# Six query copies moved to ScalarE, jobs placed anew, and the transposed probabilities copied between a round's two steps

### What does this kernel compute?

```python
Q, K, V = X @ Wq, X @ Wk, X @ Wv            # 16, 4 and 4 heads of 64
logits = einsum('bthd,bshd->bhts', Q / 8, K)  # K, V repeated 4 times
masked = where(causal & (sink | window), logits, neg)
P = exp(masked - max) ; P = P / sum(P)
Y = einsum('bhts,bshd->bthd', P, V)
x = x + Y @ Wo                               # X was layer-normed
x = x + ffn(layernorm(x))                    # ternary w1, gelu, norm, ternary w2
```

### Which lines change?

The copies of queries 4, 5, 6, 0, 1 and 2 out of PSUM go from VectorE to ScalarE. ScalarE's y_hi and pt copies stand between the exponentials of a round's first and second step, and VectorE takes y_lo ahead of the reciprocals. Jobs change places: O, K jobs come first in most rounds where Q did, and X0 goes from the end of round 3 to the head of round 4. Two of the four token tiles are normalised in round 3 instead of round 2. Since two engines now free the job banks, each bank has its own semaphore.

```diff
-        job_free = sem("job_free")
+        job_free = [sem(f"job_free{i}") for i in range(JOB_BANKS)]
...
-        JOBS_AT = {0: [("Q", 4, 0), ("O", 4, -1), ("V", 2, 0), ("T", 0, 4), ("T", 1, 4), ("T", 2, 4)],
-                   1: [("Q", 5, 0), ("K", 1, 0), ("V", 3, 0), ("T", 3, 4), ("T", 4, 4), ("T", 5, 4)],
-                   2: [("Q", 6, 0), ("O", 5, -1), ("T", 6, 4), ("T", 7, 4)],
-                   3: [("Q", 7, 0), ("O", 6, -1), ("X", 0, 1), ("B", 0, 4)],
-                   4: [("X", 1, 1), ("O", 7, -1), ("O", 0, 0), ("B", 1, 4)],
-                   5: [("Q", 0, 1), ("O", 1, 0), ("B", 2, 4)],
-                   6: [("Q", 1, 1), ("K", 0, 1)],
-                   7: [("S", 0, 3), ("Q", 2, 1), ("O", 2, 0), ("V", 0, 1), ("S", 1, 3)],
+        JOBS_AT = {0: [("O", 4, -1), ("Q", 4, 0), ("V", 2, 0), ("T", 0, 4), ("T", 1, 4), ("T", 2, 4)],
+                   1: [("K", 1, 0), ("Q", 5, 0), ("V", 3, 0), ("T", 3, 4), ("T", 4, 4), ("T", 5, 4)],
+                   2: [("O", 5, -1), ("Q", 6, 0), ("T", 6, 4), ("T", 7, 4)],
+                   3: [("Q", 7, 0), ("O", 6, -1), ("B", 0, 4)],
+                   4: [("X", 0, 1), ("X", 1, 1), ("O", 7, -1), ("O", 0, 0), ("B", 1, 4)],
+                   5: [("O", 1, 0), ("Q", 0, 1), ("B", 2, 4)],
+                   6: [("K", 0, 1), ("Q", 1, 1)],
+                   7: [("S", 0, 3), ("O", 2, 0), ("Q", 2, 1), ("V", 0, 1), ("S", 1, 3)],
                    8: [("Q", 3, 1), ("O", 3, 0), ("V", 1, 1)]}
...
-        LN_ROUNDS, XN_ROUND = {0: (0, 1), 1: (2, 3)}, 2
+        LN_ROUNDS, XN_ROUNDS = {0: (0, 1), 1: (2, 3)}, {2: (0, 1), 3: (2, 3)}
...
-        MOVE_AT = {0: (1, 0, ("Q", 4, 0)), 1: (2, 0, ("Q", 5, 0)), 2: (3, 0, ("V", 3, 0)), 8: (0, 1, ("V", 1, 1))}
+        MOVE_AT = {1: ((1, 0, ("K", 1, 0)), (2, 0, ("K", 1, 0))), 2: ((3, 0, ("V", 3, 0)),), 8: ((0, 1, ("Q", 3, 1)),)}
...
+        ACT_JOBS = [j for j in ORDER if j[0] == "Q" and j[1] not in (3, 7)]
...
+            def query_part(phase, b, job):
+                _, i, _ = job
+                offset = job_offset(phase, job)
+                ps = ps_job[offset % JOB_BANKS]
+                act.wait_ge(job_mm, at(b, JOBS, offset + 1))
+                act.activation(qq[i // REP][:, :, i % REP, :], ps[:, :].rearrange("p (h e) -> p h e", e=2), ACT.Copy,
+                               scale=SCALE).then_inc(job_free[offset % JOB_BANKS], 1)
...
                     for of, batch, job in late_jobs_before(phase, b, d):
                         if job in HI_ORDER:
                             hi_part(of, batch, job)
+                        elif job in ACT_JOBS:
+                            query_part(of, batch, job)
                     if has(phase, 0):
                         exps(b, 2 * d)
-                        exps(b, 2 * d + 1)
                     for job in early_jobs(phase, d):
                         if job in HI_ORDER:
                             hi_part(phase, b, job)
+                        elif job in ACT_JOBS:
+                            query_part(phase, b, job)
                     if has(phase, 0 if d >= 2 else -1):
                         y_hi_part(b, d - 2)
                     if has(phase, 0 if d >= 1 else -1):
                         pt_part(b, d - 1)
+                    if has(phase, 0):
+                        exps(b, 2 * d + 1)
...
                     for job in early_jobs(phase, d):
-                        lo_part(phase, b, job)
+                        if job not in ACT_JOBS:
+                            lo_part(phase, b, job)
+                    if has(phase, 0 if d >= 2 else -1):
+                        y_lo_part(b, d - 2)
                     if has(phase, 0):
                         reciprocals(b, d)
-                    if has(phase, 0 if d >= 2 else -1):
-                        y_lo_part(b, d - 2)
...
-                    if has(phase, 1) and d == XN_ROUND:
-                        for tile in range(NQ):
+                    if has(phase, 1) and d in XN_ROUNDS:
+                        for tile in XN_ROUNDS[d]:
                             normalise(b, tile)
```

More of the change, by code:

```diff
@@ L332, in hi_offset, with bank_free, taken_out, all_taken_out @@
             return n + (HIS if phase == PRE else NEXT_HIS)
+        def bank_free(b, offset):
+            return job_free[offset % JOB_BANKS], at(b, JOBS // JOB_BANKS, offset // JOB_BANKS + 1)
+        def taken_out(b, offset):
+            return job_free[offset % JOB_BANKS], at(b, JOBS // JOB_BANKS, offset // JOB_BANKS + 2)
+        def all_taken_out(eng):
+            for i in range(JOB_BANKS):
+                eng.wait_ge(job_free[i], 1 + (ALL_JOBS - i + JOB_BANKS - 1) // JOB_BANKS)
         def job_done(phase, b, kind, i):
@@ L337, in job_done @@
                 before = {FIRST: PRE, MID: MID, LAST: MID}[phase]
-                return at(b, JOBS, job_offset(before, job) - JOBS + JOB_BANKS + 1)
-            return at(b, JOBS, job_offset(phase, job) + JOB_BANKS + 1)
+                return taken_out(b, job_offset(before, job) - JOBS)
+            return taken_out(b, job_offset(phase, job))
         ALL_JOBS = B * JOBS + LAST_JOBS + DRAIN_JOBS
@@ L409, in move_values @@
             def move_values(phase, b, t, behind):
-                sp.wait_ge(job_free, at(b, JOBS, job_offset(phase, behind) + JOB_BANKS + 1))
+                sp.wait_ge(*taken_out(b, job_offset(phase, behind)))
                 for blk, slot, row, n in pieces(t):
@@ L425, in body @@
                           .then_inc(x_loaded, 16)
-                    if d in MOVE_AT and has(phase, MOVE_AT[d][1]):
-                        t, _, behind = MOVE_AT[d]
-                        move_values(phase, b, t, behind)
+                    for t, when, behind in MOVE_AT.get(d, ()):
+                        if has(phase, when):
+                            move_values(phase, b, t, behind)
                     if phase == LAST and d == 4:
-                        sp.wait_ge(job_free, job_done(phase, b, "Q", 7))
+                        sp.wait_ge(*job_done(phase, b, "Q", 7))
                         sp.dma_start(w_raw1[:, :].rearrange("p (n d) -> p n d", n=KF),
@@ L441, in _ @@
             batch_ring(sp, body)
-            sp.wait_ge(job_free, JOB_BANKS + ALL_JOBS)
+            all_taken_out(sp)
             sp.dma_start(gain2[:, :], ln2_g.partition_broadcast(P)).then_inc(gain_loaded[1], 16)
@@ L484, in lay_out_keys @@
                     if when:
-                        pool.wait_ge(job_free, at(b, JOBS, job_offset(phase, ("K", 0, 1)) + JOB_BANKS + 1))
+                        pool.wait_ge(*taken_out(b, job_offset(phase, ("K", 0, 1))))
                     else:
-                        pool.wait_ge(job_free, job_done(phase, b, "K", 1))
+                        pool.wait_ge(*job_done(phase, b, "K", 1))
                     pool.tensor_tensor(kb[:, 0, :], kt[:, 0:P], ones[:, :], ALU.mult).then_inc(keys_ready, 1)
@@ L660, in dve_gate @@
                 dve.memset(gate[:, 1 + i:2 + i], 0.0)
-            for i, (s, n) in enumerate(((job_free, JOB_BANKS), (score_free, 2), (exp_done, 2), (rec_ready, 1), (norm_done, 2),
+            for i, (s, n) in enumerate((*((x, 1) for x in job_free), (score_free, 2), (exp_done, 2), (rec_ready, 1), (norm_done, 2),
                          (pt_mm, 3), (pt_done, 1), (y_mm, 2), (y_hi_done, 2), (y_free, 1),
@@ L752, in lo_part @@
                     ins = dve.tensor_tensor(row, row, ps[:, 0:D], ALU.add)
-                ins.then_inc(job_free, 1)
+                ins.then_inc(job_free[offset % JOB_BANKS], 1)
             def result_stats(phase, b, job):
-                dve.wait_ge(job_free, at(b, JOBS, job_offset(phase, job) + JOB_BANKS + 1))
+                dve.wait_ge(*taken_out(b, job_offset(phase, job)))
                 tile = bass.ds(at(b, NQ, job[1] - NQ + NQ * job[2]), 1)
@@ L859, in body @@
                     for of, batch, job in late_jobs_before(phase, b, d):
-                        lo_part(of, batch, job)
+                        if job not in ACT_JOBS:
+                            lo_part(of, batch, job)
                     if has(phase, 0):
@@ L877, in body @@
                         build_masks()
-                    if has(phase, 1) and d == XN_ROUND:
-                        for tile in range(NQ):
+                    if has(phase, 1) and d in XN_ROUNDS:
+                        for tile in XN_ROUNDS[d]:
                             normalise(b, tile)
-                    if phase == PRE and d == XN_ROUND:
+                    if phase == PRE and d == 3:
                         weight_lo_part(0)
@@ L956, in _ @@
             batch_ring(dve, body, after_pre, hint=True)
-            dve.wait_ge(job_free, JOB_BANKS + ALL_JOBS)
+            all_taken_out(dve)
             moments_of(NT - NQ, NT)
@@ L982, in scores_of @@
                 if un.k == 0:
-                    pe.wait_ge(job_free, job_done(phase, b, "Q", REP * un.pair + 3))
+                    pe.wait_ge(*job_done(phase, b, "Q", REP * un.pair + 2))
```

(11 more changed lines are left out.)

### What does the profiler show before the change?

How to read it: one execution, slowest core, us unless ns; L and a number is a source line. 1 busy time by engine, 2 the same in 40 slices (tenths; PEclk the granted TensorE clock), 3 DMA queues, 4 the chain that set the end, 5 groups by cost and what they waited for, 6 DMA issues and landing times.

```text
span 684.2 us, 16783 instructions
## 1 busy us (share of the span) xinstructions
PE 624.4 (91%) x4860; PEld 526.2 (77%) x4860; DVE 494.3 (72%) x2304; ACT 472.0 (69%) x1553; POOL 298.5 (44%) x340
## 2 busy tenths in 40 slices
PE   1887998998999999899999989997697999999996
PEld 1666887887888778778878878885575999999995
DVE  5676677768667777776866777576775888888884
ACT  3167766766766775766676767685506999999994
POOL 1143433324244244233334234242504777777774
PEclk9999999999999999999999999997999999999999
DMA  7125010001001001000100100032000000000000
GB/s 192 34 68 163 7 38 18 1 21 31 0 4 42 6 0 35 17 0 14 37 0 1 36 14 0 23 92 102 1 1 31 24 31 23 31 23 31 24 33 31
DMA packets 23600, 21.86 MB, mean 32 GB/s; under 512 B 4928, under 2 KB 22800, under 8 KB 23568
## 3 DMA queue, kind: packets, MB, share of 16 engines
q1 hardware_dynamic: 21664, 18.85, 9.0%
q10 hardware_dynamic: 1904, 2.62, 1.4%
HBM read 10.23 MB, written 4.19 MB: 21 GB/s over the span
## 4 chain that ended last, share of the span: by engine, by line
PE 60%; ACT 17%; DVE 12%; issue 9%; DVEq 1%; DMA 1%; ACTq 0%
ACT probs L583 12%; PE ps_job L972 7%; PE ps_job L974 6%; PE ps_job L973 6%; PE ps_y L1019 6%; PE ps_score L989 5%; PE ps_pt L1000 5%; PE ps_o L1103 4%; PE ps_o L1104 4%; PE ps_z L1103 4%; PE ps_z L1104 4%; PE ps_th L1116 4%; DVE xn L814 2%; ACT y_hi L605 2%; DVE stats L798 2%
## 5 line engine op out<-in xcount | busy, mean ns | idle before, releaser
L583 ACT ACTIVATE probs<-probs,neg_max 120x128 f32<-120x128 f32 (+3 forms) x544 | 206.7, 381 | 162.5 <-DVE neg_max L774 162.5
L505 POOL TENSOR_TENSOR probs<-probs,row_rec 120x512 f32<-120x512 f32 (+1 forms) x144 | 133.7, 949 | 295.4 <-DVE row_rec L785 295.4
L583 ACT ACTIVATION_READ_ACCUMULATOR probs<-probs,neg_max 120x1 f32 (+2 forms) x544 | 101.8, 187 | 0.0
L774 DVE CUSTOM_DVE_ANT_0 probs<-ps_score,mask_block 120x128 f32<-120x128 f32 (+1 forms) x416 | 92.7, 281 | 7.7 <-issue 7.1
L1019 PE MATMUL ps_y<-pt,v_all 128*64 128x240 f32 (+3 forms) x576 | 73.3, 376 | 23.0 <-ACT pt L595 20.2
L529 POOL TENSOR_TENSOR hg<-hid,gain 128x1024 f32<-128x1024 f32 x32 | 77.1, 2409 | 36.8 <-ACT hid L640 36.8
L989 PE MATMUL ps_score<-kb,q 64*120 64x128 f32 (+3 forms) x1088 | 78.8, 283 | 3.3 <-DVE neg_max L774 3.0
L972 PE MATMUL ps_job<-wo_hi,y_hi 128*128 128x256 f32 x256 | 77.2, 301 | 0.0
L989 PEld LDWEIGHTS ps_score<-kb,q 64*120 64x120 f32 (+2 forms) x1088 | 65.2, 182 | 15.3 <-issue 4.2
L1000 PE MATMUL ps_pt<-ident,probs 120*128 120x120 f32 (+3 forms) x544 | 70.2, 272 | 2.6 <-POOL probs L505 2.6
L724 DVE TENSOR_SCALAR q<-ps_job 128x512 f32<-128x512 f32 x64 | 44.4, 693 | 38.6 <-PE ps_job L974 38.6
(11 more groups left out here) (137 smaller groups left out, 1481.2 us busy)
## 6 DMA issues: line engine op xcount, KB each, us to landing
x_all<-in_L_attn_X_dram SPq DMA_DIRECT2D x8, 512.0 KB, 3.5
out_dram<-f_out SPq DMA_DIRECT2D x32, 128.0 KB, 1.7
w_raw<-in_L_ffn_w_dram SPq DMA_DIRECT2D x2, 1024.0 KB, 7.3
v_all<-v_st SPq DMA_DIRECT2D x16, 112.0 KB
st_wq<-in_L_attn_Wq_dram ACTq DMA_DIRECT2D x1, 1024.0 KB, 8.2
st_wo<-in_L_attn_Wo_dram ACTq DMA_DIRECT2D x4, 256.0 KB, 10.6
v_all<-v_st SPq DMA_DIRECT2D x16, 64.0 KB
v_all<-v_all SPq DMA_DIRECT2D x56, 4.0 KB
```

What stands on the lines that cost most here:

```text
L505: pool.tensor_tensor(p, p, row_rec[0:un.rows, un.slot, 0:2 * un.groups].unsqueeze(2) .to_broadcast([un.rows, 2 * un.groups, un.keys]), ALU ...
L583: last = act.activation(p, p, ACT.Exp, scale=-1.0, bias=neg_max[0:un.rows, un.slot, 2 * r + g:2 * r + g + 1], accum_out=row_sum[0:un.rows, ...
L774: last = dve.tensor_tensor_reduce(probs[0:un.rows, u // 2 % 3, un.slot, group, 0:un.keys], ps_score[g][0:un.rows, col:col + un.keys], mask ...
```

### How long did it take before?

| what | before |
|---|---|
| median of 3 runs | 683.19 us (682.56 to 684.79) |
| the profiled execution | 685.99 us, span 684.2 us |
| PE busy | 624.4 us (91%) |
| DVE busy | 494.3 us (72%) |
| ACT busy | 472.0 us (69%) |
| POOL busy | 298.5 us (44%) |
| one batch, 271 to 330 us | PE 57.12, DVE 41.43, ACT 39.26 of 59 us |

### What was predicted before the run?

It took TensorE, nearly without a gap in batches of about 58.8 us, as the bound. New waits and what follows add some 0.9 us a batch, 6 us over seven batches, giving 689 us, range 674 to 699.

### Did it help?

The edit cost 5.4% of the run time.

| kernel | median | range | ratio to before |
|---|---|---|---|
| before | 683.31 us (4 runs) | 682.56 to 684.79 | |
| changed | 721.44 us (4 runs) | 720.78 to 721.78 | 1.0538 (1.0514 to 1.0563) |

A forecast was written before the change was run, and what follows sets the result against it.

The forecast's parts named there:

- both waits go: Attention rounds: bringing the pt copy forward about 1.6 us removes TensorE's waits of 0.35 and 1.53 us before the outputs.
- the loss comes through ScalarE's order: ScalarE's last four exponentials stand behind y_hi and pt (0.55 and 0.95 us), with reciprocals, bookkeeping and next masks behind them.
- so a round of it grows by about 0.4 us net: Chain through exponentials, reciprocals, bookkeeping and next masks: added copies less y_lo and its wait lengthen each round about 0.4 us.
- The credit for y_lo: VectorE's y_lo copy, 0.69 us, and the 0.5 us for which it waited were to leave the round's chain.
- 0.75 us earlier: Following the chain from round 0, masks of round 3 were to come about 0.75 us earlier.
- The waits: TensorE waits about 2.0 us for the last normalised token and 0.25 us in round 3 for probabilities, against 1.88 us before.
- unless the clock falls more often: TensorE's clock: a condition on the 689 us forecast, with no size given for more frequent falls.
- The query copies: Copies of 0.7 us each move from VectorE into ScalarE's wait of about 3 us at a round's start, costing and bringing little.
- The sum: All terms together: some 0.9 us more in a batch, 6 us over seven batches, giving 689 us.

### Why was the prediction wrong?

The main cause of the 38 us is the place of one copy. The copy of the transposed probabilities (pt, 0.95 us on ScalarE) was put ahead of the exponentials of a round's second step. Every round's reciprocals, VectorE's bookkeeping and the next round's masks wait for those exponentials, so the copy's whole length entered a chain that had little slack against TensorE in rounds 1 to 4 of each batch. With this copy alone moved back behind the exponentials, the changed kernel took 675.04 us instead of 721.44; with only ScalarE's and VectorE's order changed, the kernel before took 737.05 us (one run) instead of 685.06. Per batch the copy's place costs 6.0 us (62.36 against 56.37 us from one wait for the normalised tokens to the next): 3.6 us of idle time of TensorE, and 2.4 us of busy time, of which 2.0 us is lower clock. So 3.4 us more of chain in rounds 0 to 3 came out as 6.0 us of time.

Point by point:

- **What bounds the kernel.** The prediction said that TensorE is held up in two rounds of a batch only, by the pt copy, and that both waits go. The first held: they are 1.88 us of the 1.89 us that TensorE idles in a batch of the kernel before. In the changed kernel the long one went, but of the short one 0.25 of 0.35 us is left.
- **That the loss comes through ScalarE's order.** It said that the second four exponentials, now behind y_hi and pt, would push back reciprocals, bookkeeping and the next masks, and that TensorE would then wait for the normalised tokens in round 4 and for the probabilities in round 3. Both waits are there. The mechanism and the direction were right.
- **The step that failed: "so a round of it grows by about 0.4 us net".** It set 1.5 us of added copies against 1.2 us for y_lo and the wait ahead of it, which were to leave the chain; by these terms it is 0.3 us, not 0.4. Measured, a round grows by 1.0 us: from the first mask of round 1 to the first mask of round 4, the new order adds 2.97 us to the kernel before (24.05 against 21.08), and 3.09 us to the rest of the change (22.90 against 19.81). Of that pt is 2.85 us (with pt alone moved back the sum is 20.05) and the whole swap of y_hi and y_lo 0.24 (20.05 against 19.81). The credit for y_lo was too large. Its 0.5 us of waiting was no wait of its own: in the old order VectorE did the reciprocals while ScalarE did y_hi (until 277.38 us), and y_lo (at 277.42 us) followed at once. Two instructions of the kernel before show it:

```profile
276.94 0.17 DVE L783 TENSOR_SCALAR row_rec<-row_sum 128x8 f32<-128x8 f32 x1 [1.30 <-ACT probs L583]
277.15 0.20 DVE L785 RECIPROCAL row_rec<-row_rec 128x8 f32<-128x8 f32 x1
```

  Taking y_lo out of the way saves its own length only, 0.5 to 0.7 us, which about pays for y_hi (0.55 us), and all of pt is left. So the first masks of round 3, counted from those of round 0, came 0.5 us later (21.79 against 21.26 us) and not 0.75 us earlier.
- **The waits.** From the small growth it got a wait of 2.0 us for the tokens and 0.25 us for the probabilities. Measured were 2.63 and 1.33 us, 3.96 against the 1.88 us of before. Part of the former is that the last two tiles took 1.96 us in round 3 to normalise, where half of the 2.61 us for four is 1.3 us. But the split of the normalising is not what costs the time: with all four tiles normalised in round 2 the tokens were there in time, TensorE's next instruction waited 2.29 us for the probabilities instead, and the changed kernel took 725.66 us (one run).
- **Round 0 and the rounds behind 4.** The prediction named no loss there. Round 0 took 6.93 us from masks to masks instead of 6.35, as ScalarE there waited 0.83 us for the transposes ahead of pt, and two later rounds hold TensorE up for 0.19 and 0.15 us.
- **The clock.** The prediction left it open ("unless the clock falls more often"). It did. Taken over the 10 us from the end of the long wait, the granted clock of the changed kernel was below full in five of six batches (it is the third number from the right, behind the busy times of PE, PEld, DVE, ACT and POOL):

```profile
119.40:129.40 10.00, 9.93 (x87) 9.04 (x88) 7.35 (x47) 7.16 (x28) 1.79 (x4) 1.00 0.01 2
180.10:190.10 10.00, 9.95 (x67) 9.22 (x68) 5.90 (x38) 5.22 (x19) 1.79 (x4) 0.69 0.00 0
243.50:253.50 10.00, 9.97 (x78) 9.24 (x79) 6.46 (x44) 6.36 (x25) 1.79 (x4) 0.83 0.00 0
305.70:315.70 10.00, 9.99 (x78) 9.25 (x79) 6.35 (x44) 6.47 (x25) 1.79 (x4) 0.83 0.00 0
367.90:377.90 10.00, 9.99 (x67) 9.25 (x68) 5.93 (x40) 5.29 (x20) 1.79 (x4) 0.70 0.00 0
431.20:441.20 10.00, 9.93 (x77) 9.21 (x78) 6.49 (x45) 6.32 (x25) 1.79 (x4) 0.83 0.00 0
```

  (0.31 + 0.17 + 0.17 + 0.30 + 0.17) times 10 us is 11.2 us lost in six batches. In the two with 0.69 and 0.70 the clock had fallen 0.7 us before the wait ended, and with that it is 12.0 us. Before, two of six batches stood at 0.83 behind their long wait, 3.4 us, and four at 1.00. The clock is at the lower of its two levels (0.50, or 1.2 GHz) for 3.4 us at a time, or for 6.8 us in the two batches with 0.69 and 0.70, and full for the rest.
- **The query copies.** It said that they cost and bring little on ScalarE, as they fall into its wait at a round's start. That agrees as far as it was measured: with the old order of ScalarE and VectorE put back, they, the new placing and the split normalising together gave 681.83 us against 685.06. None of the three ran alone.
- **The sum.** It came to 0.9 us more in a batch, and 689 us. A batch grew by 4.5 us: 2.7 us of idle time and 1.8 us of busy time, of which 1.4 us is lower clock and 0.5 us stays open. The idle part is the larger waits (2.1 us), two short waits in later rounds (0.3 us), and the 0.25 us left before the outputs of round 3.

That order within an engine has this force is what the Trainium skill says under "Perfetto Trace Analysis", section "Tensor Engine Instruction (MATMUL, LD_WEIGHTS)": ScalarE, VectorE and GpSimd take instructions strictly first in, first out. The trace agrees: VectorE stood idle 1.73 us at the reciprocals in round 3, with statistics and normalising that needed nothing of them next in its program.

### What carries over to other kernels?

On engines that work in program order, moving a copy forward moves everything behind it back; ask first who waits for what it is put ahead of. Here a copy whose reader wanted it 1.5 us sooner went ahead of exponentials that a whole round's chain wanted. When a chain is reckoned after a swap, take out only what stood on it alone: work that ran inside another's wait gives nothing back when it leaves. And when TensorE's wait names a producer (xn here), give that producer its work early in one run; if the wait only moves to the next instruction, the chain ahead is the cause.

### What was not expected of the hardware?

Normalising one tile of 128 x 256 on VectorE took anything from 0.40 to 1.13 us, by what GpSimd did meanwhile. Here are the two tiles of round 2 and the two of round 3 of the changed kernel (shortest/median/longest in ns, start of the first and of the last in us), and GpSimd's scaling of the probabilities in round 3:

```profile
L840 DVE TENSOR_SCALAR xn<-x_all,moments,rstd x2: 395/762/1130, 296.5 to 296.8; 128x256 f32 x2
L840 DVE TENSOR_SCALAR xn<-x_all,moments,rstd x2: 918/1020/1123, 303.7 to 304.5; 128x256 f32 x2
303.43 2.08 POOL L518 TENSOR_TENSOR probs<-probs,row_rec 120x512 f32<-120x512 f32 x2 [3.98 <-DVE row_rec L811]
```

In round 2 the first tile began at 296.50 us, ahead of GpSimd (296.67), and took 0.40 us; the second began under GpSimd's instruction and took 1.13 us. In round 3 both began under one and took 0.92 and 1.12 us. In the kernel before, three of a batch's four tiles began under GpSimd's work (0.59, 1.12 and 0.73 us), and the fourth, behind it, took 0.40 us. In all six traces, nearly every tile that began under a scaling instruction ended 0.15 us after that instruction did, as if it had waited for it; the exceptions are six of 0.40 us that began 0.17 us before its end. So the last tile of round 3, for which TensorE waits, was ready 0.15 us after the scaling (305.66 against 305.51 us). The Trainium skill, "Perfetto Trace Analysis", section "Optimizing Scalar/DVE Operations", says that GpSimd shares an SBUF read port with VectorE. These rows fit it, but no run here took GpSimd's work away, so that it is the cause was not shown.

TensorE's clock did not follow the length of the wait alone. The long wait of the changed kernel has the same 2.63 us in all six batches, and the clock stayed full behind it in one, fell for 3.4 us in three and for 6.8 us in two. Before, waits of 1.43 to 1.53 us were followed by a lower clock in two batches of six. With the two waits nearly gone (pt alone moved back), the clock stayed full from 100 to 450 us, and its mean over the profiled run was 0.992, against 0.985 before and 0.964 in the changed kernel.
